# Layer norms of two Swin blocks: variances of all channels by one matmul, 1/sd by Ln and Exp in PSUM

**Trace summary.** How to read it: one execution, slowest core, us unless ns; L and a number is a source line. 1 busy time by engine, 2 the same in 40 slices (tenths; PEclk the granted TensorE clock), 3 DMA queues, 4 the chain that set the end, 5 groups by cost and what they waited for, 6 DMA issues and landing times. The chain is left out here.

```text
span 6030.5 us, 106230 instructions
## 1 busy us (share of the span) xinstructions
PE 5538.2 (92%) x42656; PEld 2400.2 (40%) x42656; DVE 4284.8 (71%) x6781; ACT 3924.4 (65%) x4349; POOL 2599.6 (43%) x2260
## 2 busy tenths in 40 slices
PE   6999999999999977999999997999998799999566
PEld 2222222222222212222222223666665566666355
DVE  6666666666666637998999995777775566666477
ACT  4777777777777755777777774555654355555465
POOL 2565665666565651221111222555554455555000
PEclk9999999999999998999999998999998899999688
DMA  1110101011010002111111100000000111111243
GB/s 33 25 25 15 27 16 32 8 34 25 17 25 10 17 18 57 39 26 27 25 39 39 32 15 20 18 23 19 21 22 12 29 23 19 23 19 18 75 128 93
DMA packets 214411, 179.02 MB, mean 30 GB/s; under 512 B 175712, under 2 KB 178528, under 8 KB 204704
## 3 DMA queue, kind: packets, MB, share of 16 engines
q1 hardware_dynamic: 213920, 172.23, 12.9%
HBM read 112.78 MB, written 47.71 MB: 27 GB/s over the span
## 5 line engine op out<-in xcount | busy, mean ns | idle before, releaser
L214 POOL TENSOR_TENSOR a_sum_p<-a_sum_p,a_p 128x512 f32<-128x512 f32 x960 | 1232.9, 1284 | 732.4 <-ACT a_p L265 730.4
L265 ACT ACTIVATE a_p<-a_s_ps 128x1024 f32<-128x1024 f32 x1024 | 1044.3, 1020 | 435.2 <-PE a_s_ps L460 429.4
L714 DVE TENSOR_SCALAR_CACHE_REDUCE a_p<-a_s_ps 128x1024 f32<-128x1024 f32 x1024 | 1209.8, 1222 | 72.4 <-PE a_s_ps L778 47.3
L680 ACT ACTIVATE a_p<-a_p,a_nrow 128x4096 f32<-128x4096 f32 x256 | 949.7, 3710 | 412.7 <-DVE a_nrow L717 412.7
L473 PE MATMUL a_acc<-a_p,a_vt 128*64 128x512 f32 x4096 | 1104.9, 618 | 0.6 <-ACT a_accs L251 0.6
L790 PE MATMUL a_acc<-a_p,a_vs 128*64 128x512 f32 x4096 | 1001.5, 610 | 1.5 <-ACT a_res L687 0.7
L345 DVE TENSOR_SCALAR_CACHE_REDUCE a_srow<-a_s_ps 128x1024 f32<-128x1024 f32 x512 | 626.6, 1224 | 345.7 <-PE a_s_ps L448 345.7
L355 DVE TENSOR_REDUCE a_mparts<-a_s_ps 128x1 f32<-128x1024 f32 x512 | 626.4, 1223 | 239.5 <-PE a_s_ps L448 239.5
L987 POOL TENSOR_TENSOR w_p<-w_p,w_nmx 128x1024 f32<-128x1024 f32 x256 | 487.2, 1903 | 550.1 <-DVE w_nmx L1120 550.1
L448 PE MATMUL a_s_ps<-a_ks,a_qs 96*128 96x512 f16 x2048 | 627.3, 388 | 17.7 <-DMA a_ks<-a_hb 12.9
L642 POOL TENSOR_TENSOR a_rz<-a_z,a_minus_one 128x1 f32<-128x1 f32 x256 | 141.0, 551 | 1125.5 <-ACT a_p L680 1125.5
(11 more groups left out here) (167 smaller groups left out, 7351.9 us busy)
## 6 DMA issues: line engine op xcount, KB each, us to landing
bl_s<-bl_drow SPq DMA_DIRECT2D x8, 2048.0 KB, 7.1
a_xa<-x SPq DMA_DIRECT2D x8, 1024.0 KB, 7.5
a_xr<-x SPq DMA_DIRECT2D x16, 512.0 KB, 6.7
a_rden<-a_rrow SPq DMA_DIRECT2D x64, 128.0 KB, 2.9
after_attention<-a_res SPq DMA_DIRECT2D x64, 128.0 KB, 2.4
a_xa<-after_attention SPq DMA_DIRECT2D x8, 1024.0 KB, 7.6
a_xr<-after_attention SPq DMA_DIRECT2D x16, 512.0 KB, 8.5
a_qs<-a_packed SPq DMA_DIRECT2D x32, 256.0 KB, 4.6
```

Of the source, the lines that this page charges most:

```text
L214: e.tensor_tensor(sum_p[:, y], sum_p[:, y], p[:, kt % NP, CH:UQ], ALU.add).then_inc(addp_done, 1)
L265: e.activation(p[:, kt % NP], s_ps[:, slot_b(kt)].rearrange("p a n -> p (a n)"), ACT.Exp).then_inc(exp_done, 1)
L680: e.activation(p[:, s], p[:, s], ACT.Exp, bias=nrow[:, s:s + 1], accum_out=z[:, s:s + 1]).then_inc(exp_done, 1)
L714: e.tensor_scalar(p[:, s, c * PW:c * PW + PW], s_ps[:, c % 2].rearrange("p a n -> p (a n)"), 1.0, None, ALU.mult, ALU.max, accum_out=nm[:, ...
```

**Old kernel.**

| | before |
|---|---|
| median of 3 runs | 6027.68 us (6026.14 to 6030.83) |
| profiled execution | 6032.35 us, its span 6030.5 us |
| mean granted TensorE clock in it | 0.958 of full speed |
| TensorE busy | 5538.2 us (92%) |
| VectorE busy | 4284.8 us (71%) |
| ScalarE busy | 3924.4 us (65%) |
| GpSimd busy | 2599.6 us (43%) |
| first and last start of the norms' power | 3717.1 and 5603.0 us |

**Reference program.**

```python
def layernorm(x, g, b, eps=1e-05):
    mu = x.mean(-1, keepdims=True)
    var = ((x - mu) ** 2).mean(-1, keepdims=True)
    return (x - mu) * jax.lax.rsqrt(var + eps) * g + b

def _block(x, H, W, shift, mask, ...):        # WS = 8, NH = 8, C = 64
    shortcut = x
    h = layernorm(x, n1g, n1b).reshape(B, H, W, Cc)
    ...                                        # roll by the shift, windows of 8 x 8
    qkv = (xw @ qw + qb).reshape(B_, N, 3, NH, HD).transpose(2, 0, 3, 1, 4)
    q, k, v = (qkv[0] * SCALE, qkv[1], qkv[2])
    attn = jnp.einsum('bhnd,bhmd->bhnm', q, k)
    attn = attn + bias[None]                   # and the mask, where shifted
    attn = jax.nn.softmax(attn, axis=-1)
    o = jnp.einsum('bhnm,bhmd->bhnd', attn, v).transpose(0, 2, 1, 3).reshape(B_, N, Cc)
    o = o @ pw + pb
    ...                                        # back from windows and shift
    x = shortcut + o.reshape(B, L, Cc)
    h2 = layernorm(x, n2g, n2b)
    x = x + (jax.nn.gelu(h2 @ f1w + f1b, approximate=False) @ f2w + f2b)
    return x

t = layernorm(t, pe_g, pe_b)
for i, shift in enumerate((0, SHIFT)):
    t = _block(t, H, W, shift, ...)
```

**Change tried.** The sums of squares are now made by one matmul with the same matrix that makes the means, so the variance stands in all 64 channels of a pixel at once. ScalarE takes Ln of the variance plus epsilon and then Exp of -1/2 of that, both in place in the PSUM bank; the power on GpSimd, the copy to SBUF and the eight spreading matmuls are gone. ScalarE's table set with both Ln and Exp is loaded at the start and right behind the two Gelu of a chunk.

```diff
         @block.gpsimd
-            def power(st, n):
-                e.wait_ge(norms_done[st], n * 3 + 2)
-                e.tensor_tensor(rstd[:, st], var[:, st], minus_half[:].unsqueeze(1).broadcast_to([128, 4, 2]), ALU.pow)\
-                    .then_inc(rs_done[st], 1)
...
-                if u == 0 and a is not None and LA == 2:
-                    power(0, a * LA)
...
-                if u == 1 and a is not None:
-                    power(0, a * LA + LA - 1)
-                if u == 2 and c is not None:
-                    power(1, c)
...
         @block.scalar
         def _(e):
+            e.preload_act_table_set("natural_log_exp_and_others")
             e.wait_ge(w_loaded, NLOAD)
...
-            def variance(st, n):
-                e.wait_ge(norm_ps[st], n * 3 + 2)
-                e.activation(var[:, st].rearrange("p a h -> p (a h)"), (lin_c[:] if st else lin_a[:, 0])[:, 0:8],
-                             ACT.Copy, bias=EPS).then_inc(norms_done[st], 1)
+            def deviation(st, n):
+
+                bank = lin_c[:] if st else lin_a[:, 0]
+                e.wait_ge(norm_ps[st], n * 2 + 2)
+                e.activation(bank, bank, ACT.Ln, bias=eps[:]).then_inc(norms_done[st], 1)
+                e.wait_ge(norms_done[st], n * 3 + 2)
+                e.activation(bank, bank, ACT.Exp, scale=-0.5).then_inc(rs_done[st], 1)
...
                     e.activation(g[:, h], lin_f[:, h], ACT.Gelu, bias=col("fc1_b")).then_inc(g_done, 1)
+                e.preload_act_table_set("natural_log_exp_and_others")
...
                 if u == 0 and has_a and LA == 2:
-                    variance(0, a * LA)
+                    deviation(0, a * LA)
...
                 if u == 2 and has_c:
-                    variance(1, c)
+                    deviation(1, c)
...
                 if u == 1 and has_a:
-                    variance(0, a * LA + LA - 1)
+                    deviation(0, a * LA + LA - 1)
...
         @block.vector
             def normal(st, n):
-                e.wait_ge(norm_ps[st], n * 3 + 3)
+                e.wait_ge(rs_done[st], n + 1)
                 e.tensor_tensor(xn[:, st], xc[:, st], lin_c[:] if st else lin_a[:, 0], ALU.mult).then_inc(normv_done[st], 1)
...
         @block.tensor
-            def square_sums(st, n):
+            def square_means(st, n):
                 e.wait_ge(norms_done[st], n * 3 + 1)
-                bank = lin_c[:] if st else lin_a[:, 0]
-                for a in range(4):
-                    ins = e.matmul(bank[:, 2 * a:2 * a + 2], sq[:, st, a * 128:a * 128 + 128], half_w[:],
-                                   start=True, stop=True)
-                ins.then_inc(norm_ps[st], 1)
-
-            def spread(st, n):
-                e.wait_ge(rs_done[st], n + 1)
-                for a in range(4):
-                    for h in range(2):
-                        r = slice(64 * h, 64 * h + 64)
-                        bank = lin_c[r] if st else lin_a[r, 0]
-                        ins = e.matmul(bank[:, a * 128:a * 128 + 128], rstd[:, st, a, h:h + 1].broadcast_to([128, 64]),
-                                       ident[:], start=True, stop=True)
-                ins.then_inc(norm_ps[st], 1)
+                e.matmul(lin_c[:] if st else lin_a[:, 0], mean_w[:], sq[:, st], start=True, stop=True).then_inc(norm_ps[st], 1)
...
-                if u == 2 and has_a:
-                    spread(0, a * LA + LA - 1)
...
-                if u == 0 and has_a and LA == 2:
-                    spread(0, a * LA)
...
-                if u == 2 and has_c:
-                    spread(1, c)
```

More of the change, by code:

```diff
@@ L862, in _swin @@
         mean_w = sb("mean_w", [128, 128])
-        half_w = sb("half_w", [128, 2])
         ident = sb("ident", [128, 128])
@@ L869, in _swin @@
         bias = sb("bias", [128, NV, 2, NH, WT])
-        minus_half = sb("minus_half", [128, 2])
+        eps = sb("eps", [128, 1])
         xc = sb("xc", [128, 2, CH])
         sq = sb("sq", [128, 2, CH])
-        var = sb("var", [128, 2, 4, 2])
-        rstd = sb("rstd", [128, 2, 4, 2])
         xn = sb("xn", [128, 2, CH])
@@ L910, in _swin @@
         loads = [(cols, "cols"), (wqk, "wqk2"), (wv, "wv2"), (vb, "vb2"), (wp, "wp2"), (w1, "w12"), (w2, "w22"),
-                 (mean_w, "mean_w"), (half_w, "half_w"), (ident, "ident"), (hmask, "hmask"), (rel, "rel"), (mask, "mask")]
+                 (mean_w, "mean_w"), (ident, "ident"), (hmask, "hmask"), (rel, "rel"), (mask, "mask")]
         NLOAD = 16 * len(loads)
@@ L1081, in _ @@
         def _(e):
-            e.memset(minus_half[:], -0.5).then_inc(const_done, 1)
+            e.memset(eps[:], EPS).then_inc(const_done, 1)
             e.memset(v[:], 0.0).then_inc(const_done, 1)
@@ L1096, in centre @@
             def centre(st, n, src):
-                e.wait_ge(norm_ps[st], n * 3 + 1)
+                e.wait_ge(norm_ps[st], n * 2 + 1)
                 e.tensor_tensor(xc[:, st], src, lin_c[:] if st else lin_a[:, 0], ALU.subtract).then_inc(normv_done[st], 1)
             def normal(st, n):
-                e.wait_ge(norm_ps[st], n * 3 + 3)
+                e.wait_ge(rs_done[st], n + 1)
                 e.tensor_tensor(xn[:, st], xc[:, st], lin_c[:] if st else lin_a[:, 0], ALU.mult).then_inc(normv_done[st], 1)
@@ L1336, in _ @@
                 if u == 0 and has_a and LA == 2:
-                    square_sums(0, a * LA)
+                    square_means(0, a * LA)
                 if u == 3 and has_a:
@@ L1350, in _ @@
                         first_mean(a)
-                if u == 2 and has_a:
-                    spread(0, a * LA + LA - 1)
                 if u == 2 and has_c:
-                    square_sums(1, c)
+                    square_means(1, c)
                 if quad(n):
@@ L1363, in _ @@
                 if u == 1 and has_a:
-                    square_sums(0, a * LA + LA - 1)
+                    square_means(0, a * LA + LA - 1)
                 if u == 2 and has_a:
                     query_key(a)
-                if u == 2 and has_c:
-                    spread(1, c)
                 if u == 3 and b is not None and LA == 2:
```

**Predicted.** Prediction took each chunk's scores matmuls to wait for other engines, not TensorE's queue. 31 us lost by the load, 13 us gained by spreads and some 4 us in the fill: 14 us slower, 6042 us, from 6005 to 6075.

**Outcome.** The edit hardly moved the run time (-0.21%).

The changed kernel takes 6013.65 us (median of 20 executions, 6009.26 to 6024.76) against 6027.16 us of the kernel before on the same chips: 0.9979 of it, 95% interval 0.9973 to 0.9986. It is 13.5 us faster; 14 us slower had been forecast. The profiled execution of the changed kernel takes 6016.95 us, with a span of 6015.1 us, 15.4 us less than the span before.

A forecast was written before the change was run, and what follows sets the result against it.

The forecast's parts named there:

- The load behind Gelu: Gelu step of both Swin blocks: table load ahead of the transposes' copy delays scores 0.48 us a chunk, 31 us lost.
- The spreads in a steady chunk: Norms of the Swin blocks: spreads mostly beside other work; 64 x 0.1 + 32 x 0.2 = 13 us gained.
- one multiply: Step after the first norm's variance: multiply by 1/sd starts at 4101.20 as VectorE's maxima end, not when the spread ends.
- The rival that TensorE's queue sets the pace: Swin blocks: each of 160 spreads gives back 1.09 us, 174 us, about 5854 us; held unlikely, faster overall 0.24.
- The fill: Where the pipeline fills: some 4 us gained.
- less matmul work might lower the clock: Slow-side risk: a chip with less matmul work could grant a lower clock; no size given, slower overall 0.50.

**Why the prediction was wrong.**

The prediction said 14 us slower, by a sum of three terms; the kernel became 13.5 us faster. The measured time lies in the stated range, but on the other side of no change. A Swin block works on 32 chunks, of about 28 us each in the middle of a block; fill and drain are the times in which its first chunks enter the pipeline and its last ones leave it.

**The main cause of the outcome** is that norms which stand alone became shorter: by the traces, the fills, the drains and the change from one block to the other gave back 22.6 us, where 4 had been forecast. Little else runs there beside a norm, and its chain from the squares to the multiply fell from 5.99 to 3.42 us in the first norm of the first block: GpSimd's power (1.66 us), a copy and the spreading matmuls (1.98 us at the lower clock) gave way to Ln (0.66) and Exp (0.58). Two other kernels show that this hangs on the chain and not on TensorE having less to do. With as many matmuls put back as the spread had, read by nobody, the gain in fill, drain and block change was 31.4 us, and the kernel took 6016.11 us. With the table load moved in the kernel before, and the power and the spread kept, it was only 3.9 us. About half is shown to be the chain itself: 11.4 of the 22.6 us were gained where both kernels ran at 1.2 GHz. Another 11 us were gained where the two ran at different clocks, the changed kernel being 35 us less at 1.2 GHz in these parts; the runs do not separate what chain and clock did there. The 22.6 us alone would about have made up for the longer chunks, which cost 23.4; that the kernel became faster took a second gain, the stretches at the lower clock told below.

**The load behind Gelu**, forecast at 0.48 us in each of 64 chunks, 31 us lost: right. The copy of the transposes and the scores behind it came 0.5 us later in every chunk. With the load put back behind that copy the changed kernel took 5991.38 us instead of 6013.65; with the load alone moved up, the kernel before went from 6029.94 to 6054.93 us. The Trainium skill, page ScalarE: Activation LUTs, section What ACT_TABLE_LOAD costs, gives about 1283 ns for the load and about 2.66 us for a switch with the drain that it counts. The trace agrees with the first (1.28 us), but not with the second: from Gelu's end to the copy behind the load it shows 1.31 us in all, and that is what counts here.

**The spreads in a steady chunk**, forecast to lie beside other work and to give 13 us in all: right in kind, too high in size. The prediction read one multiply as waiting for VectorE's maxima and not for the spread, though both ended within 0.1 us of each other (4101.24 and 4101.15); the changed kernel bears it out, as its Exp ends 1.83 us before the multiply, which still starts only as the maxima end. With the load moved back, a chunk of the first block was 0.14 us shorter than before, where 0.3 had been forecast, and one of the shifted block 0.01 us, where 0.1 had been: some 4 us in all. Putting the spreads' matmuls back cost 0.20 and 0.01 us a chunk. The rival that TensorE's queue sets the pace, with 5854 us, is out: TensorE lost 166 us of busy time, and the steady chunk did not follow.

**The fill**, forecast at some 4 us: this is the step that failed. It was put down without a row being read for it, and the drains were left out; together with the block change they measured 22.6 us. In these parts TensorE runs nearly half of the time at the lower clock (1.2 GHz; 181 of 389 us before), where the matmuls of the norm take nearly twice as long, and in the first norm VectorE waits 6.77 us for its multiply meanwhile. The Trainium skill, page TensorE: Matmul & The Clock Gate, section What's actually happening, says that the throttled state is the default and activity releases it. The fills agree: the first one runs 51 of 103 us at 1.2 GHz, and the spread takes 1.98 us there, among idle gaps of about 2 us, and 1.09 us in the steady chunk. The middle of the shifted block does not: in the kernel before the clock fell there nine times while TensorE was 91% busy.

**A term that was missing:** in the kernel before, eleven stretches of 3.4 us at 1.2 GHz lie in the 55 chunks between fill and drain and cost it some 16 us. The changed kernel has none in the profiled execution, so of the 23.4 us that its longer chunks should have cost only 7.6 showed. The prediction had only the opposite in mind, that less matmul work might lower the clock.

The sum by the traces: load +27.6 us over the 55 steady chunks, spreads with Ln and Exp -4.1, stretches at the lower clock -15.8, fill, drain and block change -22.6, everything else -0.4, which makes -15.3 us; the two spans differ by 15.4.

**What stays open** is what calls the short stretches. In the profiled executions the 55 chunks had none in the two kernels without the spread's matmuls (the changed kernel, with the load ahead of the copy or behind it). The four kernels with as many matmuls had some: eleven before, five with the load moved up in the kernel before, one in the changed kernel with idle matmuls, and seven with idle matmuls and the load behind the copy. So TensorE's work seems to have a part in it, but one and eleven at the same work show that it is not alone, and the seven came without a wait for GpSimd. The longer chunk is not the answer either: with the load moved up in the kernel before, the shifted block went from nine to one, but the first block from two to four, and the cost was 15.1 us, hardly less. Each kernel was profiled in one execution, so small counts may differ in others.

**What to carry to other kernels.**

Price a shorter chain separately in the steady loop and in the fill and drain: work that hides behind other engines in the loop stands bare at both ends, and there it runs at the clock that a partly idle TensorE is granted (here 1.2 GHz for 181 of 389 us). Place a table load where ScalarE waits anyway; here the same table load cost 0.5 us a chunk ahead of a copy that the next matmul needed, and next to nothing behind it. Before a forecast, compare the length of several chunks and their granted clock: a single clean chunk hid 16 us here.

**What the runs showed of the hardware.**

The granted clock fell to 1.2 GHz for 3.4 us in the midst of a loop in which TensorE was 91% busy (the shifted block before: 24.5 us of 26.84), and stayed at 2.4 GHz in the changed kernel's, where it was 83% busy (22.6 us of 27.32). A busier TensorE was thus not the safer one. Nor does the busy share decide it: with idle matmuls in the changed kernel TensorE was 90% busy in the shifted block (24.5 of 27.3 us), and the clock fell once in 28 chunks. In the kernel before, TensorE idles 1.20 us in every chunk of the shifted block until the copy of the transposes is done, and eight of the nine falls come within 0.2 us after the matmuls behind that wait have started. One of them, where the clock falls at 5179.23:

```profile
5179.16 1.97 PE L1240 MATMUL w_sp<-w_kb,w_q 32*64 32x256 f32 x16 [1.20 <-ACT w_pt L1037]
```

The same matmuls take 1.09 us at 2.4 GHz. All seven falls of the changed kernel with idle matmuls and the load behind the copy come at this place too, again after 1.20 us. The wait itself does not call them, as most chunks have it without a fall, and the changed kernel idles 1.71 us at the same place in every chunk and keeps its clock.
